# Masked attention on eight cores: how the inputs are laid out and read, the idle products, and the queues of the stores

## The chip, the cores and the metric

One Trainium2 chip, one launch on all eight of its cores. The metric is the device time in microseconds of the slowest core. The cores share nothing: each computes 512 of the 4096 output rows from its own inputs.

## The reference

For x (4096 x 256) and adj (4096 x 4096), all float32:

```python
h = relu(layernorm(x))                      # no scale, no shift
q, k, v = h @ Wq.T + bq, h @ Wk.T + bk, h @ Wv.T + bv
mask = graph_id[:, None] == graph_id[None, :]   # graph_id from ptr (33 borders)
a = where(mask, q @ k.T / 16, 0.0)
scores = (a + adj + adj) * where(mask, 1.0, -1000000.0)
out = x + (softmax(scores, axis=-1) * mask) @ v
```

ptr holds the borders of 32 graphs of 64 rows each, which cover rows 0 to 2047; all rows from 2048 on belong to one graph. So the first half has small graphs, the second half one big one. The kernel compares ptr with those regular borders at run time and takes a general path if it differs; with the inputs given it takes the regular path.

## The kernel before

**Work of a core.** A core has four tiles of 128 rows: two of the big graph (t = 0, 1, "big tiles") and two of small graphs (t = 2, 3). The keys are put in an order of the core's own: first the 2048 rows of the big graph, beginning with the core's own two tiles (xk, 16 tiles of 128 x 256), then the rest. Keys of another graph enter the row's softmax with a factor of a million, so the big tiles need real scores against 2048 keys and only a minimum and an exponential over the other 2048 numbers of adj (the "off" part); a small tile needs scores against its own 128 keys, and minimum and exponentials over all 4096 numbers of its rows.

**Stages.** (1) G = Wq-transposed times Wk on TensorE (L1032), which folds both projections into one, and folded biases (L1041, L1049). (2) Layer norm of xk by groups of 2, 2, 4, 4, 4 tiles, and of the two small tiles: moments on VectorE (L704 to L718), root on GpSimd (L381, L385), normalising with ReLU on ScalarE (L521) or GpSimd (L443). (3) The tiles are turned on TensorE (L1064), rounded to a high part on ScalarE (L536) and a low part on VectorE (L730). (4) Queries from G (L1077), rounded the same way. (5) Scores of the big tiles in four blocks of 512 keys (L1083, L1088), each joined with adj and reduced to a minimum on VectorE (L748). (6) For the off parts a minimum on VectorE (L760), then an exponential on ScalarE (L568); for the scores an exponential (L560). (7) The probabilities are turned (L1119) and multiplied with h (L1139), then with Wv (L1166). (8) Sums, quotient, bias times share of the row inside the graph, and the row x itself are added: bias_step and xo on GpSimd (L425, L429), last sums on VectorE (L843, L852) and on GpSimd (L435).

**What sets the order.** Every engine has its list of instructions, written out by hand, and waits on counting semaphores. All engines read the flag `path` (is ptr regular?) before they go on: a comparison on VectorE (L697, L699), which waits for the load of ptr, and a load of the flag into a register on each engine (L319). Ahead of that TensorE runs WARM = 8 products of a unit matrix, whose result nobody reads (L1027, after GpSimd has built the matrix), and G, which waits for prep_sb.

**Loads.** All but ptr are issued by SyncE in one row (L335 to L351): x group 0, prep (Wq, bq, Wk, bk), x groups 1 to 4, adj block 0, xo (the core's own four tiles of x), adj blocks 1 to 3 (512 columns of both big tiles), the off part of each big tile (1 MB each), WvT, bv_bc, and for the two small tiles first the right half (tile 2, tile 3), then the left half (1 MB each). ScalarE issues ptr. ptr and bv are read spread: every one of the 128 partitions reads the same 132 bytes of ptr, the same 1024 bytes of bv (L499, L347). x_keys lies in HBM as 128 rows of 16 KB, and a load of a group takes 2 or 4 KB of each; adj lies as rows of 16 KB, and a load takes 2 or 8 KB of each. The own two tiles of the big graph are read twice: into xk, where normalising overwrites them, and into xo, which is added at the end.

**Stores.** SyncE issues the four stores of 128 KB in the order 2, 0, 1, 3, each after its out_ready, and waits for all (L353 to L356).

## Time and profile before

| | us |
|---|---|
| time, three runs: median (lowest to highest) | 68.33 (67.89 to 69.31) |
| profiled execution: span of the slowest core (core 2), taken as its own time | 68.8 |
| profiled execution: spans of the eight cores | 62.3 to 68.8 |
| VectorE, busy on core 2 | 47.0 |
| ScalarE, busy | 40.5 |
| GpSimd, busy | 33.5 |
| 12.59 MB moved, mean 183 GB/s | |

The span runs from the core's first instruction to its last. The eight cores run the same list of instructions on different rows, so that what differs between them is when loads land and at which clock TensorE runs. TensorE's busy time (53.2 us) counts overlapping instructions and says little. The times of a view count from the start of that core's span.

### The profile page before, as it was taken

How to read it: one execution, taken by the hardware profiler on the slowest of the kernel's cores; microseconds unless marked ns; L12 is line 12 of the kernel's file. 1: busy time of each engine (PE TensorE's matmuls, PEld its weight loads, DVE VectorE, ACT ScalarE, POOL GpSimd, SP SyncE). 2: the span in 40 equal slices, each digit the busy share in tenths (PEclk: the TensorE clock that was granted, in tenths of full speed). 3: DMA queues.
4: the chain of work that ended last, by engine and by line, in shares of the span. 5: the costliest groups of instructions: out<-in, count | busy, mean ns of one | idle time of the engine just before them, and what ended most of it. 6: DMA issues, size and time to landing. Idle time of an engine off the chain costs nothing.

```text
span 68.8 us, 992 instructions; the slowest of 8 cores (62.3 to 68.8 us)
## 1 busy us (share of the span) xinstructions
PE 53.2 (77%) x278; PEld 45.6 (66%) x278; DVE 47.0 (68%) x148; ACT 40.5 (59%) x80; POOL 33.5 (49%) x58
## 2 busy tenths in 40 slices
PE   0991000999999899999999969999999999991000
PEld 0990000879878596888778848898989999880000
DVE  4400025899430998999796989999989998788000
ACT  0000007247925948976948999999799999802000
POOL 5000000577898208997680095999889000854000
PEclk9999999999999999999999999999999999999955
DMA  0688799999999999868999999510000000002340
GB/s 0 128 114 141 150 279 332 289 363 392 318 320 354 350 349 309 204 121 190 301 310 329 338 348 386 214 43 0 10 0 0 0 0 0 0 10 54 110 160 5
DMA packets 3978, 12.59 MB, mean 183 GB/s; under 512 B 512, under 2 KB 1152, under 8 KB 3200
## 3 DMA queue, kind: packets, MB, share of 16 engines
q1 hardware_dynamic: 3824, 12.46, 59.7%
q8 instruction: 4, 0.07, 0.4%
q14 instruction: 6, 0.05, 0.3%
q10 hardware_dynamic: 144, 0.02, 0.2%
HBM read 11.95 MB, written 0.52 MB: 181 GB/s over the span
## 4 chain that ended last, share of the span: by engine, by line
PE 50%; DMA 16%; ACT 11%; DVE 5%; POOL 4%; issue 4%; SPq 1%; DVEq 0%; POOLq 0%; ACTq 0%
DMA prep_sb<-prep 16%; PE score_bank L1088 11%; PE turn_bank L1139 8%; PE query_bank L1077 7%; PE score_bank L1083 6%; ACT adj_sb L568 6%; PE turn_bank L1064 6%; PE score_bank L1032 6%; PE turn_bank L1119 3%; PE small_bank L1041 2%; POOL xo L429 2%; POOL out_sb L425 1%; PE small_bank L1175 1%; ACT Q_hi L552 1%; ACT diag L573 1%
## 5 line engine op out<-in xcount | busy, mean ns | idle before, releaser
L760 DVE TENSOR_SCALAR_CACHE_REDUCE adj_sb<-adj_sb 128x1024 f32<-128x1024 f32 (+1 forms) x8 | 14.0, 1745 | 0.0
L568 ACT ACTIVATE adj_sb<-adj_sb,off_bound 128x1024 f32<-128x1024 f32 (+1 forms) x8 | 12.6, 1576 | 0.0
L381 POOL TENSOR_TENSOR rstd<-var_eps,half 128x2 f32<-128x2 f32 (+1 forms) x6 | 5.2, 874 | 14.9 <-DVE minus_mean L718 14.9
L1139 PE MATMUL turn_bank<-PT,xk 128*128 128x256 f32 x40 | 9.6, 382 | 0.6 <-DVE PT L858 0.6
L1032 PE MATMUL score_bank<-prep_sb 128*128 128x256 f32 x8 | 3.8, 654 | 6.4 <-DMA prep_sb<-prep 6.4
L1139 PEld LDWEIGHTS turn_bank<-PT,xk 128*128 128x128 f32 x40 | 7.2, 190 | 1.6 <-DVE PT L858 0.8
L521 ACT ACT_TABLE_LOAD x1 | 1.3, 1283 | 10.8 <-DVE path L699 10.8
L1032 PEld LDWEIGHTS score_bank<-prep_sb 128*128 128x128 f32 x8 | 2.5, 332 | 7.3 <-DMA prep_sb<-prep 6.7
L521 ACT ACTIVATE xk<-xk,shift,rstd 128x256 f32<-128x256 f32 x11 | 6.1, 606 | 1.6 <-POOL shift L385 1.6
L704 DVE BATCH_NORM_STATS2 moments<-xk 128x6 f32<-128x256 f32 x16 | 5.7, 414 | 1.2 <-issue 1.0
L748 DVE CUSTOM_DVE_ANT_0 adj_sb<-score_bank,adj_sb 128x512 f32<-128x512 f32 x8 | 5.5, 686 | 1.1 <-PE score_bank L1088 1.1
L536 ACT CAST hT_hi<-turn_bank 128x512 fp32r<-128x512 f32 (+1 forms) x10 | 4.5, 506 | 2.1 <-PE turn_bank L1064 2.0
L1083 PE MATMUL score_bank<-hT_hi,Q_hi 128*128 128x512 f32 x16 | 5.2, 416 | 0.3 <-ACT hT_hi L536 0.3
L1077 PE MATMUL query_bank<-hT,G 128*128 128x256 f32 x16 | 5.3, 492 | 0.0
L1088 PE MATMUL score_bank<-hT_hi,Q_lo 128*128 128x512 f32 x16 | 5.2, 407 | 0.0
L560 ACT ACTIVATE adj_sb<-adj_sb,bound 128x512 f32<-128x512 f32 (+1 forms) x6 | 5.2, 864 | 0.0
L1027 PE MATMUL query_bank<-ident 128*128 128x128 f32 x16 | 3.8, 431 | 1.7 <-POOL ident L365 1.7
L1088 PE MATMUL score_bank<-hT_lo,Q_hi 128*128 128x512 f32 x16 | 5.0, 392 | 0.0
L697 DVE TENSOR_TENSOR ptr_same<-ptr_row,ptr_drawn 128x33 f32<-128x33 int32 x1 | 0.2, 196 | 6.8 <-DMA ptr_row<-ptr 6.8
L1064 PE MATMUL turn_bank<-ident,xk 128*128 128x128 f32 x32 | 4.8, 291 | 0.0
L730 DVE TENSOR_TENSOR hT_lo<-turn_bank,hT_hi 128x256 fp32r<-128x256 f32 (+1 forms) x8 | 4.2, 552 | 0.8 <-ACT hT_hi L536 0.8
L1064 PEld LDWEIGHTS turn_bank<-ident,xk 128*128 128x128 f32 x32 | 4.2, 152 | 0.8 <-issue 0.2
(115 smaller groups left out, 128.1 us busy)
## 6 DMA issues: line engine op xcount, KB each, us to landing
adj_sb<-adj SPq DMA_DIRECT2D x6, 1024.0 KB, 24.0
adj_sb<-adj SPq DMA_DIRECT2D x4, 512.0 KB, 13.3
xk<-x_keys SPq DMA_DIRECT2D x3, 512.0 KB, 10.3
prep_sb<-prep SPq DMA_DIRECT2D x1, 514.0 KB, 10.7
xk<-x_keys SPq DMA_DIRECT2D x2, 256.0 KB, 9.3
xo<-x_own SPq DMA_DIRECT2D x1, 512.0 KB, 11.5
out<-out_sb SPq DMA_DIRECT2D x4, 128.0 KB, 3.2
WvT<-wv_t SPq DMA_DIRECT2D x1, 256.0 KB, 16.5
```

Of the source, the lines that this page charges most:

```text
L381: pool.tensor_tensor(rstd[:, s], var_eps[:, s], half[:, 0:1].broadcast_to([P, len(t)]), ALU.pow).then_inc(rstd_ready, 1)
L521: act.activation(h_tile(t), x_tile(t), ACT.Relu, bias=shift[:, t:t + 1], scale=rstd[:, t:t + 1]).then_inc(h_ready, 1)
L568: act.activation(s, s, ACT.Exp, bias=off_bound[:, t:t + 1], scale=-OFF_SCALE, accum_out=sums[:, t, n:n + 1]).then_inc(off_summed[t], 1)
L704: last = dve.bn_stats(moments[:, i, :], x_tile(i))
L748: dve.tensor_tensor_reduce(a, score_bank[t][:], a, -2.0, BIG, ALU.add, ALU.min, in_min[:, t, c:c + 1]).then_inc(scored[t], 1)
L760: dve.tensor_scalar(a, a, 1.0, None, ALU.mult, ALU.min, accum_out=off_min[:, i, k:k + 1]).then_inc(off_done[i], 1)
L1032: last = pe.matmul(score_bank[0][:, i * D:(i + 1) * D], prep_sb[:, o, W_Q + i * P:W_Q + (i + 1) * P], prep_sb[:, o, W_K:W_K + D], start=(o ...
L1064: last = pe.transpose(turn_bank[g % 2][i][:, cols(k)], h_tile(t)[:, cols(i)], ident[:])
L1077: last = pe.matmul(query_bank[:, j * BW:(j + 1) * BW], G[:, i, cols(j)], hT_32[:, kept, i, 0:BW], start=(i == 0), stop=(i == KD - 1))
L1083: pe.matmul(bank, Q_hi[:, j, q], hT_hi[:, j, keys], start=(j == 0), stop=False)
L1088: last = pe.matmul(bank, a[:, j, q], b[:, j, keys], start=False, stop=(b is hT_lo and j == KD - 1))
L1139: last = pe.matmul(acc_bank[i][:, 0:BW], a[:, k, cols(i)], b[:, k * BW:(k + 1) * BW], start=(p == 0 and k == 0), stop=(p == PAIRS - 1 and ...
```

## The change

Six edits:

1. **ptr and bv are not read spread.** ptr is read once, into one partition (132 bytes); the comparison runs on one partition. bv is copied to 128 rows on the host and joined to Wv: one load of 384 KB, wv_sb, in the place of WvT and bv_bc. The general path reads the spread ptr for itself.
2. **Closed load blocks.** On the host, x_keys and adj are cut into the blocks that the loads take, each of them contiguous in HBM. What lands where in SBUF, and the order of the loads, stay.
3. **Own rows kept.** Normalising writes the own two big tiles to a tile of their own, h_own; xk keeps their x, and the last sums read that. xo is loaded for the two small tiles alone: 256 KB in the place of 512 KB.
4. **Table loaded early.** ScalarE loads its function table behind the issue of ptr, ahead of the wait for the flag.
5. **Idle products from the first clear on.** VectorE clears a tile `warm` as its first instruction. TensorE runs 10 products of it, waits for x group 0, runs 5 more, then waits for prep and the unit matrix.
6. **Stores on two queues.** SyncE issues tiles 2 and 0, ScalarE tiles 3 and 1.

```diff
-        ptr_row = sb("ptr_row", [P, NG], I32)
+        ptr_row = sb("ptr_row", [1, NG], I32)
+            h_own = sb("h_own", [P, BT, D], to=regular)
...
         def h_tile(t):
+            if t < BT:
+                return h_own[:, t, :]
             return xk[:, t, :] if t < KT else h_small[:, t - KT, :]
...
             def load_x(g):
-                s = slice(GROUPS[g][0], GROUPS[g][-1] + 1)
-                sp.dma_start(xk[:, s, :], x_keys[:, s, :]).then_inc(x_in[g], 16)
+                a, n = GROUPS[g][0], len(GROUPS[g])
+                sp.dma_start(xk[:, a:a + n, :], x_keys[a * P * D:(a + n) * P * D].rearrange(
+                    "(p t d) -> p t d", p=P, t=n)).then_inc(x_in[g], 16)
             def load_adj(c):
                 s = slice(c * CH, (c + 1) * CH)
-                sp.dma_start(adj_sb[:, 0:BT, s], adj[0:BT, :, s].rearrange("t p k -> p t k")
-                             ).then_inc(adj_in[c], 16)
+                sp.dma_start(adj_sb[:, 0:BT, s], adj[c * BLOCK:(c + 1) * BLOCK].rearrange(
+                    "(p t k) -> p t k", p=P, t=BT)).then_inc(adj_in[c], 16)
+            def load_rows(n, i, s):
+                a = NC * BLOCK + n * P * H
+                return sp.dma_start(adj_sb[:, i, s], adj[a:a + P * H].rearrange("(p k) -> p k", p=P))
...
-            sp.dma_start(xo[:], x_own).then_inc(own_in, 16)
+            sp.dma_start(xo[:, BT:OT, :], x_small).then_inc(own_in, 16)
...
-            sp.dma_start(WvT[:], wv_t).then_inc(wv_in, 16)
-            sp.dma_start(bv_bc[:], bv.rearrange("(a d) -> a d", a=1).broadcast_to([P, D])
-                         ).then_inc(bv_in, 16)
+                load_rows(t, t, slice(OFF, N)).then_inc(off_in[t], 16)
+            sp.dma_start(wv_sb[:], wv_bv).then_inc(wv_in, 16)
...
-            for t in (*range(BT, OT - 1), *range(BT), OT - 1):
-                sp.wait_ge(out_ready[t], 1)
-                sp.dma_start(out[t], out_sb[:, t, :]).then_inc(stored, 16)
+            sp.wait_ge(out_ready[OT - 2], 1)
+            sp.dma_start(out[OT - 2], out_sb[:, OT - 2, :]).then_inc(stored, 16)
+            sp.wait_ge(out_ready[0], 1)
+            sp.dma_start(out[0], out_sb[:, 0, :]).then_inc(stored, 16)
             sp.wait_ge(stored, OT * 16)
...
                     for t in range(BT):
                         pool.wait_ge(bias_step[t], 1)
-                        pool.tensor_tensor(xo[:, t, :], xo[:, t, :], out_sb[:, t, :], ALU.add
+                        pool.tensor_tensor(xk[:, t, :], xk[:, t, :], out_sb[:, t, :], ALU.add
                                            ).then_inc(sum_step[0], 1)
...
-            act.dma_start(ptr_row[:], ptr.rearrange("(a d) -> a d", a=1).broadcast_to([P, NG])
-                          ).then_inc(ptr_in, 16)
+            act.dma_start(ptr_row[:], ptr.rearrange("(a d) -> a d", a=1)).then_inc(ptr_in, 16)
+            act.preload_act_table(ACT.Exp)
...
                 scale_rows(OT - 1)
+                act.wait_ge(out_ready[OT - 1], 1)
+                act.dma_start(out[OT - 1], out_sb[:, OT - 1, :]).then_inc(stored, 16)
+                act.wait_ge(out_ready[BT - 1], 1)
+                act.dma_start(out[BT - 1], out_sb[:, BT - 1, :]).then_inc(stored, 16)
...
+            dve.memset(warm[:], 0.0).then_inc(warm_clear, 1)
             for mask, _, outside in masks:
...
                     dve.scalar_tensor_tensor(out=out_sb[:, i, :], in0=bank, scalar=scale[:, i:i + 1],
-                                             in1=xo[:, i, :], op0=ALU.mult, op1=ALU.add
+                                             in1=xk[:, i, :], op0=ALU.mult, op1=ALU.add
...
+            pe.wait_ge(warm_clear, 1)
+            for _ in range(WARM):
+                pe.matmul(query_bank[:, 0:P], warm[:], warm[:], start=True, stop=True)
+            pe.wait_ge(x_in[0], 16)
+            for _ in range(WARM_ON):
+                pe.matmul(query_bank[:, 0:P], warm[:], warm[:], start=True, stop=True)
             pe.wait_ge(ident_ready, 3)
-            for _ in range(WARM):
-                pe.matmul(query_bank[:, 0:P], ident[:], ident[:], start=True, stop=True)
-
             pe.wait_ge(prep_in, 16)
```

The order of the instructions at the three places of which the prediction speaks. TensorE at the start of the program, before:

```order
1 L1027 MATMUL query_bank<-ident 128x128 [waits ident_ready]
2 L1027 MATMUL query_bank<-ident 128x128 x7
3 L1032 MATMUL score_bank<-prep_sb 128x256 [waits prep_in]
4 L1032 MATMUL score_bank<-prep_sb 128x256 x3
5 L319 TENSOR_LOAD path [waits path_known]
6 L319 ISA x2
7 L1053 COMPARE_AND_BRANCH
8 L1064 MATMUL turn_bank<-ident,xk 128x128 [waits h_ready]
9 L1064 MATMUL turn_bank<-ident,xk 128x128 x3
```

and after the change (warm is the cleared tile, x_in0 the landing of x group 0):

```order
1 L1053 MATMUL query_bank<-warm 128x128 [waits warm_clear]
2 L1053 MATMUL query_bank<-warm 128x128 x9
3 L1056 MATMUL query_bank<-warm 128x128 [waits x_in0]
4 L1056 MATMUL query_bank<-warm 128x128 x4
5 L1062 MATMUL score_bank<-prep_sb 128x256 [waits prep_in,ident_ready]
6 L1062 MATMUL score_bank<-prep_sb 128x256 x3
7 L331 TENSOR_LOAD path [waits path_known]
8 L331 ISA x2
9 L1083 COMPARE_AND_BRANCH
```

G now stands behind fifteen idle products and behind the landing of x group 0 as well as that of prep.

SyncE's queue from the off parts of adj to its end, before:

```order
8 L345 DMA adj_sb<-adj 128x2048 x2
9 L346 DMA WvT<-wv_t 128x512
10 L347 DMA bv_bc<-bv 128x256
11 L351 DMA adj_sb<-adj 128x2048 x4
12 L355 DMA out<-out_sb 128x256 [waits out_ready2]
13 L355 DMA out<-out_sb 128x256 [waits out_ready0]
14 L355 DMA out<-out_sb 128x256 [waits out_ready1]
15 L355 DMA out<-out_sb 128x256 [waits out_ready3]
```

and after:

```order
8 L350 DMA adj_sb<-adj 128x2048 x2
9 L363 DMA wv_sb<-wv_bv 128x768
10 L350 DMA adj_sb<-adj 128x2048 x4
11 L369 DMA out<-out_sb 128x256 [waits out_ready2]
12 L371 DMA out<-out_sb 128x256 [waits out_ready0]
13 L81 UNCONDITIONAL_BRANCH [waits stored]
```

Two of the four stores and the spread load of bv have left it. The two stores stand at the end of ScalarE's list, whose last rows in the regular path are now:

```order
62 L599 ACTIVATE factor<-lag 128x8 [waits weigh_step]
63 L583 ACTIVATE adj_sb,sums<-adj_sb,off_bound 128x2048 [waits off_ready3]
64 L605 ACTIVATE out_sb<-wv_sb,in_part 128x256 [waits sum_step0,wv_in]
65 L612 ACTIVATE out_sb<-out_sb,scale 128x256 [waits sum_step1,biased1]
66 L672 DMA out<-out_sb 128x256 [waits out_ready3]
67 L674 DMA out<-out_sb 128x256 [waits out_ready1]
```

Nothing stands behind them there; before, row 65 was the last.

## Rows read from the trace of the kernel before

**Rows 1.** Spans and granted clock of the cores, three of eight.

```profile
core 2: 68.8 us, clock 0.974
core 3: 65.0 us, clock 0.980
...
core 7: 62.3 us, clock 0.995
```

**Rows 2.** Chain that ended last, core 2: start us, us, what.

```profile
1.17 10.68 DMA prep_sb<-prep
...
11.90 3.78 PE score_bank L1032 x8
...
18.03 3.31 PE query_bank L1077 x8
...
62.71 0.72 POOL out_sb L435
```

**Rows 3.** Timeline of core 2: start, us, engine, instruction, [idle before it, releaser].

```profile
1.69 3.78 PE L1027 MATMUL query_bank<-ident 128*128 128x128 f32 x16 [1.69 <-POOL ident L365]
...
9.55 0.20 DVE L697 TENSOR_TENSOR ptr_same<-ptr_row,ptr_drawn 128x33 f32<-128x33 int32 x1 [6.81 <-DMA ptr_row<-ptr]
...
10.82 1.28 ACT L521 ACT_TABLE_LOAD   x1 [10.82 <-DVE path L699]
10.99 0.75 DVE L704 BATCH_NORM_STATS2 moments<-xk 128x6 f32<-128x256 f32 x2 [1.02 <-issue]
...
13.42 1.09 ACT L521 ACTIVATE xk<-xk,shift,rstd 128x256 f32<-128x256 f32 x2 [1.32 <-POOL shift L385]
...
44.95 2.27 DVE L760 TENSOR_SCALAR_CACHE_REDUCE adj_sb<-adj_sb 128x2048 f32<-128x2048 f32 x1
```

**Rows 4.** DMA issues of core 2: count, KB each, us from issue to landing.

```profile
bv_bc<-bv SPq DMA_DIRECT2D x1, 128.0 KB, 18.7
ptr_row<-ptr ACTq DMA_DIRECT2D x1, 16.5 KB, 8.8
```

**Rows 5.** Stretches of core 2: busy by engine, granted clock, DMA share, GB/s.

```profile
3.00:5.00 2.00, 2.00 (x11) 2.00 (x11) 0.00 (x0) 0.00 (x0) 0.00 (x0) 1.00 0.91 124
...
11.00:27.00 16.00, 14.82 (x57) 12.04 (x58) 11.63 (x51) 10.16 (x23) 9.73 (x16) 1.00 1.03 341
...
29.00:31.00 2.00, 2.00 (x13) 1.67 (x12) 1.93 (x9) 1.51 (x4) 1.95 (x2) 1.00 0.72 125
```

**Rows 6.** The same of core 3.

```profile
9.00:25.00 16.00, 15.72 (x84) 12.71 (x84) 14.96 (x59) 12.14 (x29) 13.87 (x22) 1.00 1.00 323
...
29.00:31.00 2.00, 2.00 (x12) 1.67 (x11) 1.96 (x6) 0.24 (x1) 0.12 (x1) 1.00 0.96 169
```

**Rows 7.** The same of core 7.

```profile
29.00:31.00 2.00, 2.00 (x10) 1.33 (x9) 1.53 (x5) 1.42 (x3) 2.00 (x2) 1.00 1.05 348
```

**Rows 8.** Chain that ended last, core 3.

```profile
15.37 26.91 DMA adj_sb<-adj
...
42.30 2.29 DVE adj_sb L760 x2
...
59.67 0.72 POOL out_sb L435
```

**Rows 9.** Timeline of TensorE on core 1.

```profile
9.60 3.48 PE L1032 MATMUL score_bank<-prep_sb 128*128 128x256 f32 x8 [4.13 <-DMA prep_sb<-prep]
...
14.30 1.99 PE L1077 MATMUL query_bank<-hT,G 128*128 128x256 f32 x8
```

**Rows 10.** Stretches of core 1; the granted clock is the number before the DMA share.

```profile
10.00:12.00 2.00, 2.00 (x6) 1.54 (x6) 1.90 (x12) 0.68 (x2) 1.18 (x3) 0.50 1.05 369
...
14.00:16.00 2.00, 2.00 (x11) 1.73 (x11) 1.93 (x11) 2.00 (x7) 1.81 (x4) 1.00 0.99 373
```

**Rows 11.** The stores on core 2: ns min/median/max of an issue, and landings.

```profile
L355 SPq DMA_DIRECT2D out<-out_sb x4: 348/430/1907, 62.5 to 65.3; - x4
...
DMA to landing us min/median/max: 2.1/3.2/3.6
```

More of the change, by code:

```diff
@@ L34, with build_program @@
 I32 = mybir.dt.int32
-def build_program(nc, ptr, prep, wv_t, bv, x_keys, x_own, x_rest, adj, row_ids, key_ids, out):
+def build_program(nc, ptr, prep, wv_bv, x_keys, x_small, x_big, x_rest, adj, row_ids, key_ids, out):
     NG = ptr.shape[0]
-    D = x_own.shape[2]
-    KT = x_keys.shape[1]
+    D = x_small.shape[2]
+    KT = x_keys.shape[0] // (P * D)
     H = KT * P
@@ L1314 @@
         xs = x[order]
+        own_adj = adj[rows][:, order]
+        big = own_adj[:own].reshape(-1, P, N)
+        small = own_adj[own:].reshape(-1, P, N)
+        blocks = [big[:, :, c:c + 512].transpose(1, 0, 2) for c in range(0, H, 512)]
+        blocks += [t[:, H:] for t in big]
+        blocks += [t[:, H:] for t in small] + [t[:, :H] for t in small]
         maps.append({
@@ L1317 @@
             "prep": prep,
-            "wv_t": wv_t,
-            "bv": bv,
-            "x_keys": tiles(xs[:H]),
-            "x_own": tiles(x[rows]),
+            "wv_bv": wv_bv,
+            "x_keys": np.concatenate([tiles(xs[P * i:P * j]).ravel() for i, j in (
+                (0, 2), (2, 4), (4, 8), (8, 12), (12, 16))]),
+            "x_small": tiles(x[rows[own:]]),
+            "x_big": tiles(x[rows[:own]]),
             "x_rest": tiles(xs[H + own:]),
-            "adj": np.ascontiguousarray(adj[rows][:, order]).reshape(-1, P, N),
+            "adj": np.concatenate([b.ravel() for b in blocks]),
             "row_ids": np.ascontiguousarray(rows.reshape(-1, P).T),
```

63 lines of the change are left out of this document (37 added, 26 removed).

## The prediction

> **What bounds the kernel now.** I first read the cores' spans: 62.3 to 68.8 us for the same instructions, so 6.5 us hang on when loads land and on TensorE's clock [rows 1]. Then the chain that ended last, of the slowest core and of another.
>
> On core 2 the chain opens with the landing of prep: issued at 1.17, landed 10.68 later. G starts at 11.90 and takes 3.78, the queries end at 18.03 + 3.31 = 21.34, the last sum at 62.71 + 0.72 = 63.43, the span at 68.8 [rows 1, 2]. So 11.9 us pass before the first useful product, the work from the end of the queries to the last sum takes 42.1, the tail behind it 5.4.
>
> On core 3 the chain opens with a load of adj: issued at 15.37 and landed at 42.28, it is the left half of tile 2 (third from the end of SyncE's list). From VectorE's minimum over it at 42.30 to the last sum at 60.39 pass 18.1 us [rows 8]. The landing of the stream of loads is thus the second bound, close behind the first.
>
> The timeline of the start shows three things. The spread load of ptr, 132 bytes per partition, lands after 8.8 us [rows 4]; VectorE stood 6.81 for it, and the moments begin 1.44 after it, at 10.99 [rows 3]. TensorE's idle products end at 1.69 + 3.78 = 5.5, and it stands from there to 11.9. G's 8 records take 3.78 and those of the queries, of equal shape, 3.31; on core 1, in stretches with a granted clock of 0.50 and 1.00 (1.2 and 2.4 GHz), they take 3.48 and 1.99 [rows 9, 10]. Core 2 thus ran at the lower level up to the queries' end, though its clock column reads 1.00 [rows 5]: I go by the durations.
>
> The stretches give the rates. Core 2 moved 124 GB/s while ptr was under way (3 to 5 us), at a DMA share of 0.91, and 341 from 11 to 27. From 29 to 31, inside the 18.7 us in which the spread load of bv was under way, it moved 125; core 3 moved 169 there against 323 from 9 to 25 [rows 4 to 6]. Core 7, the fastest, shows 348 from 29 to 31 [rows 7], though it read bv as well: evidence for a cost of spread reads, not proof.
>
> **The change part by part**, on core 2's own 68.8 us (0.5 above the median of the runs).
>
> *G starts earlier.* ptr becomes one packet; a store alone lands in 2.1 [rows 11], so ptr lands at 0.73 + 2.1 = 2.8, VectorE is through its clears by then, and the flag is known at 3.3. The moments start 1.44 after the landing, 4.3, if x group 0 is there. It and prep are 0.79 MB, 2.4 us at 323 to 341 GB/s; with the latency of 2.1 behind the issue, prep is there at 5.3 to 7 (the upper end for rings that lag). The idle products: 8 took 3.78, 0.47 each at most; ten from 1.1 on end at 5.4 to 5.8, five more at 6.9 if the clock has risen, at 7.9 if not. So the products, not prep, decide: G at 6.9, from 11.90: **-5.0**. The bounds are 0 (prep lands as late as before) and -6.6 (prep at 5.3 with no products ahead of it).
>
> The normalised rows are no later: 13.42 - 10.99 = 2.43 from the moments to ScalarE's first ReLU, and 1.09 for both [rows 3], so done at 7.9, before G ends. The early table load (1.28) saves nothing: it ended at 12.1, and the ReLU waited to 13.42 for GpSimd's shift. Cover gone, it would cost 0.3 in the new order (flag at 4.3, table to 5.7, ReLU at 6.8: still covered). The new clear costs VectorE one memset under waits.
>
> *Higher clock.* With products almost without a gap from 1.1 on, I take the clock as risen when G starts: 1.99 for its shape at the upper level, 3.78 before: -1.8. From G's end (15.68) to the queries' end core 2 took 5.66; core 1, at 1.00, took 16.29 - 13.08 = 3.21 [rows 2, 9]: -2.45. Together **-4.2**; the bounds are 0 and -4.2. Queries end at 6.9 + 2.0 + 3.2 = 12.1.
>
> *Bound by the stream.* From 12.1 the work of 42.1 ends at 54.2, if each load is there. VectorE's minimum over the left half of tile 2 started at 44.95 [rows 3], 23.6 behind the queries, so it is wanted at 35.7. Ahead of and with it 10.6 MB are read (x 2.1, prep 0.53, adj blocks 2.1, xo 0.26, off parts 2.1, wv_sb 0.39, small tiles 3.15). At 323 to 341 GB/s that is 31 to 33 us, from a start near 2.9, plus 1 for rings that lag: 35 to 37, middle 36.3. **+0.6**, with bounds 0 and +5.3 (41.0: as much hole as core 3 had). xo's saved 0.26 MB (0.8 us) is in that.
>
> *Closed blocks.* The packets keep their sizes. The undisturbed rates do not look like a layout that suffers, so I count nothing; the gain or loss of a tenth of the rate would be 3 us of the stream. The Trainium skill, "DMA: Bandwidth & Descriptors", Latency and other measured facts, says that row pitches at large powers of two slow DMA and that tiles should be padded or laid out contiguously; its smallest pitch is 512 KiB, ours is 16 KB. Its "HBM Reference", Access, puts a core's share at about 358 GB/s with both cores of a pair streaming; by that as an estimate the 10.6 MB land at 33.5, the 0.6 goes, and closed blocks could bring no more. Core 2's 341 lies just under it.
>
> *Own rows kept* moves no instruction and changes no size on an engine: 0. bv_in's waits become wv_in's, a load one place earlier: 0.
>
> *Stores.* Of four issues one took 1907 ns against a median of 430, and the last left at 65.33, 1.9 after its tile was ready [rows 11]. The slow one was the third, behind two stores not yet landed. With two on each queue there is no third: ScalarE issues tile 3 at 63.5 and tile 1 by 63.9. **-1.4**, bounds -0.4 and -1.9. The Trainium skill speaks against this: "DMA: Bandwidth & Descriptors", Issuing engines are not separate DMA queues, says that several issuing engines save only sequencer time, usually little. By that the edit would bring -0.4 (one issue of 430 ns less) and the sum would be 1.0 higher. The row of 1907 ns decides for me.
>
> Sum for core 2: 68.8 - 5.0 - 4.2 + 0.6 - 1.4 = 58.8. The metric is the slowest of eight. Phases of the clock and lags of rings still differ by core; I add half of the 2.45 that a late clock costs behind G: **60.0 us**.
>
> **Rivals.**
> (a) *The stream is the bound on the slowest core.* The load of tile 2 lands at 38.5 or later, because the hole has another cause than bv, or the average stays at 300. For: the hole lies on core 3 well behind ptr, and core 7 had none with the same bv. With the tail of 5.4 - 1.4 = 4.0 that is 38.5 + 18.1 + 4.0 = 60.6, up to 63.1 with the hole entire (41.0); I take 61.8.
> (b) *The clock stays low on one core.* If x group 0 lands at 6.5 or later, there is a gap behind the ten products; all fifteen and G run at half: G from 8.6 to 12.3, queries' end 12.3 + 5.66 = 18.0 at the worst, 15.5 where it rises behind G. 15.5 + 42.1 + 4.0 = 61.6 up to 64.1; I take 62.5. For: before, eight products did not raise it on core 2.
> (c) *The spread reads are not what slows the start.* All loads begin at once on eight cores, and 124 GB/s may be that. Then x group 0 and prep land as before, G stays near 11.9, and only part of the clock (-2.0) and the stores (-1.4) count: 65.4.
> (d) *The other side: closed blocks slow the loads.* 16 rings that read one contiguous megabyte could strike the same part of HBM, as in the stretches at 125 [rows 5]. Price: the chain of core 3 with the landing of tile 2 at t ends at t + 18.1 + 4.0. From t = 47.6, an average of 237 GB/s over 10.6 MB, it is above 69.7, slower by 2%; at 225 it gives 72.1. Against: the undisturbed 4 KB and 8 KB packets of before ran at the same rates with either length.
> (e) *No change to speak of*: (c) with a start that is only reshuffled, five idle products ahead of G costing 2.2 where x group 0 lands just ahead of prep: 68.
>
> **How the numbers follow.** Forecast 60.0: 0.46; (a) 0.21; (b) 0.14; (c) 0.12; (d) 0.03; (e) 0.04. About 2% is what a measurement of this kernel can tell from no change. Forecast, (a), (b) and (c) are all more than 2% below 68.33: faster 0.93; (e) within 2%: 0.04; (d) slower: 0.03. The range: the lower end takes all bounds on the good side on the slowest core, 58.8 less 0.6 (stream), 0.5 (stores) and 0.2 (start): 57.5; the upper reaches over (a) and (b), 64.0. Left out are (c), (d), (e), 0.19.
>
> **What would show it.** Right: ptr's wait on VectorE under 1 us; moments by 5; G between 6.5 and 8, with about 2 us for its 8 records; over 300 GB/s from 3 us on and no stretch under 250 before 35; the minimum over tile 2's left half with a wait under 1.5; no store issue over 0.6 us, and a tail of about 4. Wrong: prep landing after 9 without ptr's packets (c); G's start set by the idle products while prep had landed by 5 (the products then cost what they bring); a hole near 29 us (a); 3.5 or more for G and for the queries (b); long packets throughout (d).

## The result and the profile after

| | before | after |
|---|---|---|
| time, four runs each on one chip: median (lowest to highest), us | 68.49 (67.89 to 69.31) | 64.46 (63.81 to 64.98) |
| ratio, 95% interval | | 0.941 (0.928 to 0.954) |
| profiled execution: longest span | 68.8 | 62.7 (its own time 64.61) |
| mean of the eight cores: G starts / takes | 9.23 / 3.69 | 7.25 / 1.96 |
| mean: end of the queries | 16.92 | 12.43 |
| mean: first minimum over an off part | 27.99 | 24.26 |
| mean: last sum | 60.93 | 56.44 |
| mean: from the last sum to the end of the span | 4.53 | 4.39 |

The change brings 4.0 us where 8.3 was forecast, and 64.46 lies just above the range's upper end of 64.0. The rows of the table that are means are read from the timelines of all eight cores. Ratios are to the kernel before on the same chip and count undisturbed executions only, medians and ranges count all, and three of the experiments below had too few undisturbed ones for a ratio. "By the ratios" below means a difference of two ratios, taken of 68.3 us; where their intervals overlap, it is no more than a hint.

The spans after, three of eight; the slowest core is now 6 [rows 1]:

```profile
core 0: 62.6 us, clock 0.989
...
core 3: 59.4 us, clock 1.000
...
core 6: 62.7 us, clock 0.957
```

The start of the timeline of core 2, which answers to [rows 3]:

```profile
1.05 4.64 PE L1053 MATMUL query_bank<-warm 128*128 128x128 f32 x20 [1.05 <-DVE warm L711]
...
2.91 0.18 DVE L723 TENSOR_TENSOR ptr_same<-ptr_row,ptr_drawn 1x33 f32<-1x33 int32 x1
...
4.33 0.75 DVE L730 BATCH_NORM_STATS2 moments<-xk 128x6 f32<-128x256 f32 x2 [1.03 <-DMA xk<-x_keys]
...
6.93 1.90 PE L1062 MATMUL score_bank<-prep_sb 128*128 128x256 f32 x8
...
10.05 1.99 PE L1107 MATMUL query_bank<-hT,G 128*128 128x256 f32 x8
```

The wait of 6.81 for ptr is gone, the moments start at 4.33 (10.99), G at 6.93 (11.90), and both G and the queries take the 1.9 to 2.0 us of the upper level. The stretches of core 2 [rows 5]:

```profile
3.00:5.00 2.00, 2.00 (x11) 2.00 (x11) 0.94 (x4) 0.00 (x0) 0.00 (x0) 1.00 0.96 279
11.00:27.00 16.00, 14.52 (x76) 11.28 (x75) 14.44 (x49) 12.04 (x28) 13.90 (x19) 1.00 1.01 327
29.00:31.00 2.00, 2.00 (x10) 1.70 (x9) 1.44 (x7) 2.00 (x6) 0.00 (x0) 1.00 0.93 315
```

279 GB/s in place of 124, and 315 in place of 125: both holes are filled on this core. What did not go as forecast stands in the chain of core 6, which now opens with another load [rows 2, 8]:

```profile
2.11 8.23 DMA xk<-x_keys
10.37 1.42 DVE moments L730 x4
...
12.54 1.02 POOL rstd L397
13.63 0.21 POOL shift L401
...
14.38 0.82 ACT Q_hi L567 x2
...
15.83 1.61 PE score_bank L1113 x4
...
57.32 0.72 POOL out_sb L450
```

x group 2 lands at 10.34, its moments, root and shift end at 13.84, and only then does ScalarE round the queries, which TensorE had finished at 12.28. ScalarE's and TensorE's timelines of this core, and its stretches, say why and what it costs:

```profile
13.87 0.60 ACT L536 ACTIVATE xk<-xk,shift,rstd 128x256 f32<-128x256 f32 x1 [1.69 <-POOL shift L401]
14.38 0.82 ACT L567 ACTIVATE Q_hi<-query_bank,c_col 128x256 fp32r<-128x256 f32 x2
...
15.83 1.61 PE L1113 MATMUL score_bank<-hT_hi,Q_hi 128*128 128x512 f32 x4 [2.24 <-ACT hT_hi L551]
```

```profile
16.00:17.00 1.00, 1.00 (x4) 0.80 (x4) 1.00 (x4) 0.50 (x2) 1.00 (x2) 0.67 1.02 363
17.00:18.00 1.00, 1.00 (x6) 0.80 (x5) 1.00 (x4) 0.07 (x1) 0.82 (x2) 0.50 1.00 328
```

In ScalarE's list the first tile of x group 2 stands ahead of the queries' rounding; it waits 1.69 for the shift, TensorE behind it 2.24, and then the granted clock falls to 0.50 until 19.7. The first off-part minimum comes 12.4 us behind that shift here, and 11.05 to 11.2 on six of the seven cores whose clock stays at 1.00 there.

Core 0 is as late (span 62.6) for another reason. There the load of tile 2's left half is on its way from 13.43 on and lands at 39.34, and VectorE stands for it:

```profile
13.43 25.91 DMA adj_sb<-adj
39.36 2.29 DVE adj_sb L786 x2
```

```profile
39.36 2.29 DVE L786 TENSOR_SCALAR_CACHE_REDUCE adj_sb<-adj_sb 128x2048 f32<-128x2048 f32 x1 [1.70 <-DMA adj_sb<-adj]
```

Its last sum ends at 57.48, 18.1 behind that landing, as on core 3 before. So two paths end within 0.1 us of each other: on core 6 by x group 2 and the clock, on core 0 by the stream of loads. Of the other cores only core 3 waits for this load, 0.27.

Last, the stores on core 6 [rows 11]:

```profile
L672 ACTq DMA_DIRECT2D out<-out_sb x1: 375/375/375, 58.1 to 58.1; - x1
L674 ACTq DMA_DIRECT2D out<-out_sb x1: 1757/1757/1757, 58.5 to 58.5; - x1
...
DMA to landing us min/median/max: 2.1/2.8/3.8
```

The slow issue is not gone with the third store of a queue; it is now the fourth of all, and the second of its queue.

### The profile page after: what moved, and what is told of

It reads as the page before. It is cut to its first block, busy times and chain, and to the rows that moved or that the text cites. A ratio compares the mean times of both kernels' runs of the same rounds, so it can differ in the third digit from the quotient of the medians.

```text
span 62.7 us, 1021 instructions; the slowest of 8 cores (59.2 to 62.7 us)
## 1 busy us (share of the span) xinstructions
PE 52.9 (84%) x292; PEld 45.8 (73%) x292; DVE 47.2 (75%) x149; ACT 40.5 (65%) x80; POOL 33.4 (53%) x58
## 4 chain that ended last, share of the span: by engine, by line
PE 42%; DMA 13%; ACT 12%; DVE 9%; POOL 7%; issue 6%; SPq 2%; DVEq 0%; POOLq 0%
DMA xk<-x_keys 13%; PE score_bank L1118 13%; PE turn_bank L1169 9%; PE score_bank L1113 7%; ACT adj_sb L583 6%; PE turn_bank L1094 6%; PE turn_bank L1149 3%; PE query_bank L1107 3%; DVE moments L730 2%; POOL xk L444 2%; POOL rstd L397 2%; POOL out_sb L440 2%; PE small_bank L1205 1%; ACT Q_hi L567 1%; SPq L340 1%
## 5 line engine op out<-in xcount | busy, mean ns | idle before, releaser
L1169 PE MATMUL turn_bank<-PT,xk 128*128 128x256 f32 x32 | 7.6, 379 | 0.0
L536 ACT ACTIVATE xk<-xk,shift,rstd 128x256 f32<-128x256 f32 x9 | 5.0, 600 | 3.4 <-POOL shift L401 3.4
L1169 PEld LDWEIGHTS turn_bank<-PT,xk 128*128 128x128 f32 x32 | 5.8, 190 | 0.6
L1118 PE MATMUL score_bank<-hT_hi,Q_lo 128*128 128x512 f32 x16 | 5.7, 437 | 0.0
L1053 PE MATMUL query_bank<-warm 128*128 128x128 f32 x20 | 4.6, 429 | 1.1 <-DVE warm L711 1.1
L1113 PEld LDWEIGHTS score_bank<-hT_hi,Q_hi 128*128 128x128 f32 x16 | 2.8, 197 | 3.5 <-issue 2.6
L1053 PEld LDWEIGHTS query_bank<-warm 128*128 128x128 f32 x20 | 4.3, 331 | 1.0 <-DVE warm L711 1.0
L1149 PE MATMUL turn_bank<-ident,adj_sb 128*128 128x128 f32 x32 | 4.7, 273 | 0.0
L440 POOL TENSOR_SCALAR out_sb<-wv_sb,in_part 128x256 f32<-128x256 f32 x1 | 0.9, 931 | 7.0 <-DVE in_part L853 7.0
L1149 PEld LDWEIGHTS turn_bank<-ident,adj_sb 128*128 128x128 f32 x32 | 3.9, 140 | 0.7
## 6 DMA issues: line engine op xcount, KB each, us to landing
adj_sb<-adj SPq DMA_DIRECT2D x4, 512.0 KB, 13.4
xo<-x_small SPq DMA_DIRECT2D x1, 256.0 KB, 11.7
```

Source lines behind the costliest of these rows:

```text
L1053: pe.matmul(query_bank[:, 0:P], warm[:], warm[:], start=True, stop=True)
L1113: pe.matmul(bank, Q_hi[:, j, q], hT_hi[:, j, keys], start=(j == 0), stop=False)
L1118: last = pe.matmul(bank, a[:, j, q], b[:, j, keys], start=False, stop=(b is hT_lo and j == KD - 1))
L1149: last = pe.transpose(prob_bank[p % 2][:, cols(k * BT + t)], adj_sb[:, t, cols(2 * p + k)], ident[:])
L1169: last = pe.matmul(acc_bank[i][:, 0:BW], a[:, k, cols(i)], b[:, k * BW:(k + 1) * BW], start=(p == 0 and k == 0), stop=(p == PAIRS - 1 and ...
```

## The experiments

The runs came in five sets, each on a chip of its own with runs of the kernel before beside it. Times are medians, lowest and highest in brackets; an event given without a core is the mean over the eight cores of the profiled execution, and "shift 2" is the start of GpSimd's shift of x group 2.

### One part undone

**The changed kernel again.**

> The changed kernel again, as the base of the three runs beside it. It should come out 3.5 to 4.5 us below the kernel before (64.3 to 64.7). The time should lie about 1.9 us above the longest span of its eight cores, and if that holds for the kernel before too, its longest spans are near 66.5 in most executions and the 68.8 of the profiled one was a long draw.

63.61 (62.84 to 64.39), ratio 0.927 (0.917 to 0.937). G at 7.06, queries' end 12.24, first off minimum 24.39, last sum 56.37. It is the base for the next three.

**ptr read spread again.**

```diff
-act.dma_start(ptr_row[:], ptr.rearrange("(a d) -> a d", a=1))
+act.dma_start(ptr_row[:], ptr.rearrange("(a d) -> a d", a=1).broadcast_to([P, NG]))
```

The comparison runs on 128 partitions again as well.

> The changed kernel with ptr read spread again (132 bytes to each of 128 partitions, comparison on 128 partitions); all else stays. Theory A (the spread read of ptr slows the first loads): prep lands 2 to 4 us later, rates from 3 to 7 us fall from about 230 to 110 to 190 GB/s, G starts at 8 to 11 in the place of 7, and 2 to 3 us of the gain are gone: 66.5 to 67.5. Rival (all early loads are slow by themselves, and the closed blocks or the smaller xo made them faster): G starts where it did, only the flag is later; 64.5 to 65.2.

65.80 (65.42 to 67.68), ratio 0.966 (0.954 to 0.977). G at 8.86 and 2.68 long, queries' end 15.59, shift 2 at 14.23. The issue, and a stretch of core 3, where the base moved 179 GB/s:

```profile
ptr_row<-ptr ACTq DMA_DIRECT2D x1, 16.5 KB, 6.2
```

```profile
3.00:5.00 2.00, 2.00 (x11) 2.00 (x11) 0.00 (x0) 0.00 (x0) 0.00 (x0) 1.00 0.24 70
```

By the ratios it is 2.6 us behind the base. So 128 reads of the same 132 bytes, 16.5 KB in all, hold up the loads beside them, and about half of the gain hangs on this one load.

**bv read spread again**, 128 KB, in place of the host's copies.

```diff
-sp.dma_start(wv_sb[:], wv_bv).then_inc(wv_in, 16)
+sp.dma_start(wv_sb[:, 0:KD, :], wv_bv).then_inc(wv_in, 16)
+sp.dma_start(bv_bc, bv.rearrange("(a d) -> a d", a=1).broadcast_to([P, D])).then_inc(bv_in, 16)
```

> The changed kernel with bv read spread again, behind the load of Wv. Theory A (128 reads of the same kilobyte slow all loads beside them): the stretch of 100 to 200 GB/s near 27 to 32 us is back on most cores, the left half of tile 2 lands at 40 to 41 in the place of 36 to 39, and the cores become bound by the stream: 65.5 to 66.5. Rival (the slow stretch came from something else): no slow stretch, 64.5.

65.14 (64.32 to 66.89). The start is as in the base; the stretch of 25 to 27 us on core 3, first here, then in the base:

```profile
25.00:27.00 2.00, 2.00 (x10) 1.55 (x10) 1.69 (x5) 2.00 (x5) 1.24 (x2) 1.00 0.84 132
```

```profile
25.00:27.00 2.00, 2.00 (x10) 1.65 (x10) 1.97 (x4) 2.00 (x5) 1.20 (x3) 1.00 0.99 294
```

The minimum over tile 2's left half starts at 39.17 in place of 37.97, the last sum ends at 57.27 in place of 56.37. The time stays a little under the 65.5 to 66.5 expected. The hole near 29 us of the kernel before [rows 5, 6] was bv.

**The old layout of x and adj** (rows of 16 KB, of which a load takes 2, 4 or 8).

```diff
-sp.dma_start(adj_sb[:, 0:BT, s], adj[c * BLOCK:(c + 1) * BLOCK].rearrange("(p t k) -> p t k", p=P, t=BT))
+sp.dma_start(adj_sb[:, 0:BT, s], adj[0:BT, :, s].rearrange("t p k -> p t k"))
```

> The changed kernel with x_keys and adj in HBM as before (rows of 16 KB of which a load takes 2 to 8 KB); all else stays. Theory (the layout does nothing at this pitch): rates of 320 to 335 GB/s from 9 to 25 us as before, time within 0.5 us of the changed kernel. Rival (closed blocks bring part of the gain): rates lower by a tenth, the stream 3 us later, 65.5 to 66.5.

64.83 (64.14 to 66.39), ratio 0.953 (0.945 to 0.961): 1.2 us behind the base in the median, 1.8 by the ratios. That lies between theory and rival. From 11 to 24 us the mean of the cores is 326 GB/s against 334 in the base (core 3: 319 against 334), from 1 to 7 us 179 against 203, and these early stretches are uneven (core 0 moves 64 from 5 to 7 us, 216 in the base). Shift 2 is 0.6 later and the first off minimum 1.2; but the profiled execution was the longest of its six (66.39), so these two are rather too large.

**A second set, its base:**

> The changed kernel, base of the three beside it: 63.5 to 64.5 us.

63.83 (62.92 to 64.37), ratio 0.928 (0.916 to 0.940).

**The old idle products** (eight, of the unit matrix).

```diff
-for _ in range(WARM): pe.matmul(query_bank[:, 0:P], warm[:], warm[:], ...)
-pe.wait_ge(x_in[0], 16)
-for _ in range(WARM_ON): pe.matmul(query_bank[:, 0:P], warm[:], warm[:], ...)
 pe.wait_ge(ident_ready, 3)
+for _ in range(8): pe.matmul(query_bank[:, 0:P], ident[:], ident[:], ...)
```

> The changed kernel with the idle products as before (8 products of the unit matrix once GpSimd has built it, then the wait for prep). Theory B (the fifteen products raise the clock before G and keep it): without them G's 8 records take about 3.7 us in the place of 2.0 on most cores, the queries end 2 us later, but the cores then wait for x group 2 anyway, so 0.5 to 1.5 us are lost: 64.3 to 65.5. Rival (the idle products only delay G, the chain through x group 2 sets the pace whatever the clock): no loss, 63 to 64.

63.95 (63.80 to 64.16), ratio 0.937 (0.931 to 0.943). G takes 3.28, the queries end 1.56 later (13.57), shift 2 0.13 later, the last sum 0.54 later (56.73 for 56.19), and by the ratios the time is 0.6 later, with intervals that overlap. A third of the delay arrives: what paces behind the queries is mostly something else.

**One queue for the stores.**

```diff
+for t in (*range(BT), OT - 1):
+    sp.wait_ge(out_ready[t], 1)
+    sp.dma_start(out[t], out_sb[:, t, :]).then_inc(stored, 16)
-act.dma_start(out[OT - 1], ...); act.dma_start(out[BT - 1], ...)
```

> The changed kernel with all four stores on SyncE in the old order. Theory C (one slow issue and late landing come from a 16 KB fetch of instructions that blocks one ring, whichever queue issues): the tail from the last sum to the end of the span stays at 3.5 to 5.4 us, time within 0.5 us of the base. Rival (the prediction's: the third store on one queue waits for the first): 1 to 1.4 us are lost.

64.83 (63.36 to 66.38), too wide for a verdict; the tail is 4.44 against the base's 4.27, where single cores have 3.6 to 5.5. The second queue brings some 0.2 at most.

**One tile of group 2 on GpSimd** in place of two, one of group 3 as before.

```diff
-NORM_ON_POOL = (0, 0, 2, 1, 2, 0)
+NORM_ON_POOL = (0, 0, 1, 1, 2, 0)
```

> The changed kernel with one tile of x group 2 normalised on GpSimd in the place of two (ScalarE takes the other). Theory D (behind the queries the pace is set by landing of x group 2, moments, root and GpSimd's normalising, and the root of group 3 queues behind it): the third group's shift comes 1.2 us earlier, VectorE's first minimum over an off part 0.5 to 1.2 us earlier, time 0.5 to 1 us lower. Rival (TensorE's list alone sets the pace): no change or slower by ScalarE's extra 0.6.

64.13 (64.00 to 64.61), ratio 0.940 (0.933 to 0.947). The shift of group 3 comes 1.03 earlier, the first off minimum 0.1 later, still 11.4 behind shift 2; the 0.5 to 1 us expected of theory D are not there. The root of group 3 does not pace.

### What paces behind the queries

**Base of the third set:**

> The changed kernel again, for the chip of this set. 63.6 to 64.5 us. From the shift of x group 2 to the first off-part minimum 11.0 to 11.1 us on cores whose granted clock stays at 1.00 between 14 and 20 us, and 12.2 to 12.5 us on the one or two cores where it falls to 0.50; one of the latter is the slowest or second slowest core.

64.13 (63.31 to 65.42), ratio 0.933 (0.924 to 0.942). In this execution no core lost the clock, so its profile does not show what its longer runs (64.85 and 65.42) had.

**Idle products in TensorE's wait.**

```diff
 spread_weights()
+for _ in range(6):
+    pe.matmul(score_bank[0][:, 0:P], warm[:], warm[:], start=True, stop=True)
 scores_high(0, 0)
```

> Six idle products of 128x128 are put into TensorE's wait for the second group's rounded keys (0.9 to 2.4 us long in the changed kernel). Theory C (clock): TensorE's clock falls to 0.50 on one or two cores because TensorE stands idle there; with the idle products it stays at 1.00 on all eight cores, from the shift of x group 2 to the first off-part minimum it is 11.0 to 11.6 us on every core, and the time is 0.3 to 1.0 us below the changed kernel beside it. Rival N (not TensorE's own idleness): the clock still falls on one or two cores and the time is within 0.3 us of it. Rival B (in the way): where the wait was under 1.4 us, the idle products delay the scores by up to 0.5 us, and since these cores are not the slowest, the time doesn't show it.

63.67 (63.41 to 63.95), ratio 0.937 (0.931 to 0.944). TensorE's timeline on core 3:

```profile
13.71 1.50 PE L1216 MATMUL score_bank<-warm 128*128 128x128 f32 x12
15.02 1.16 PE L1113 MATMUL score_bank<-hT_hi,Q_hi 128*128 128x512 f32 x4
```

The clock stays at 1.00 on all eight cores from 11 to 24 us, and from shift 2 to the first off minimum it is 11.0 to 11.7. That is what theory C asks for, but the base's own profile shows it too. Nor does the time decide: the median is 0.46 lower, by the ratios it is 0.3 higher (0.937 against 0.933, with intervals that overlap), and the last sum stands at 56.03 (55.95). Whether these products hold the clock is not shown by this run.

**ScalarE takes the queries first.**

```diff
-normalise(2, slice(0, 1))
 act.wait_ge(w_ready, 1)
 take_query(0, Q_hi, q_hi_ready)
 round_turned(1)
 take_spread()
-normalise(2, slice(1, None))
+normalise(2)
```

> ScalarE takes the queries and rounds the second group before it normalises the first tile of x group 2 (in the changed kernel that tile's activation stands ahead and waits for the shift, up to 2.0 us). Theory S (the shift of x group 2 and GpSimd's normalising behind it pace the work): the first score products start 0.8 to 1.5 us earlier, but the turning of group 2 still starts at the shift + 3.0 to 3.1 us, because GpSimd's two tiles and their maximum end there; from the shift to the first off-part minimum stays 11.0 to 11.1 us on undisturbed cores. Time within 0.4 us of the changed kernel beside it. Rival Q (ScalarE's order paces): the first off-part minimum comes 0.8 us or more earlier on all cores, and the time falls by 0.8 us or more.

62.95 (62.70 to 63.58), ratio 0.928 (0.920 to 0.937): 1.2 below the base in the median, but 0.3 by the ratios, which is within the 0.4 of theory S and within the noise. The timeline of core 0, ScalarE and then TensorE:

```profile
13.07 0.84 ACT L567 ACTIVATE Q_hi<-query_bank,c_col 128x256 fp32r<-128x256 f32 x2 [0.53 <-PE query_bank L1106]
```

```profile
14.55 1.17 PE L1112 MATMUL score_bank<-hT_hi,Q_hi 128*128 128x512 f32 x4 [0.27 <-ACT hT_hi L551]
16.24 1.07 PE L1093 MATMUL turn_bank<-ident,xk 128*128 128x128 f32 x8 [0.53 <-ACT xk L536]
```

The wait ahead of the scores is 0.27, but the turning of group 2 still starts 3.10 behind shift 2 (13.14), and the first off minimum 11.0 to 11.6: theory S held. The first wait, in which the clock was lost elsewhere, is gone (0.6 to 2.0 us on the cores of the base, 0.27 to 0.28 here), and no core has a stretch at 0.50 between 11 and 24 us; the base's profile had none either.

**x group 3 loaded ahead of group 2.**

```diff
-for g in range(1, SMALL):
+for g in (1, 3, 2, 4):
     load_x(g)
```

> x group 3 is loaded ahead of x group 2 (512 KB each), so group 2 lands later by about 1.6 us (512 KB at the 310 to 330 GB/s of that stretch) and nothing else of the kernel is touched. Theory S: the shift of x group 2 comes 1.4 to 1.8 us later (at 14.3 to 14.8 us in the mean), from it to the first off-part minimum it stays 11.0 to 11.6 us, so the minimum, the last sum and the time are later by 1.3 to 2.0 us (65.2 to 66.2). Rival Q (the queries' end paces, as it did in the kernel before, where the minimum came 11.1 us behind it): the first off-part minimum moves by under 0.5 us.

66.24 (65.85 to 67.60), ratio 0.976 (0.966 to 0.985). Shift 2 is 2.0 later (14.78), the first off minimum 3.3 (27.18), though the queries end where they did (12.13). The path is the one theory S names, but the delay is larger than its 1.3 to 2.0 us, by the clock. TensorE on core 7, then on core 2, and a stretch of core 7:

```profile
17.39 2.04 PE L1113 MATMUL score_bank<-hT_hi,Q_hi 128*128 128x512 f32 x4 [3.89 <-ACT hT_hi L551]
```

```profile
16.13 1.17 PE L1113 MATMUL score_bank<-hT_hi,Q_hi 128*128 128x512 f32 x4 [3.52 <-ACT hT_hi L551]
```

```profile
17.00:19.00 2.00, 1.61 (x4) 1.35 (x5) 2.00 (x7) 1.07 (x4) 2.00 (x2) 0.50 1.03 336
```

The waits are 2.8 to 4.1 us, and seven of eight cores lose the clock; their distance from shift 2 to the first off minimum is 12.1 to 13.4. Core 2, which stood 3.52, kept it, and has 11.09. The shift of x group 2 paces, and a wait of TensorE there costs a second time, by the clock, on most but not all cores.

### Where the tail comes from

**The untaken branch left out** (on all four engines the general path).

```diff
-with act.Else():
-    take_G()
-    ...
```

> The branch for other group borders is left out on all four engines that have one (it isn't executed with these inputs); all that is executed stays. In the changed kernel the store issue of ScalarE that comes last takes 0.8 to 1.8 us and the end of the span comes 4.2 to 4.6 us behind the last sum (mean of the cores); beside these stores lie instruction fetches of the profile's queues q8 and q14. Theory F (fetch): the fetches are of the code that stands behind the untaken branch; without it they are gone or earlier, no store issue is over 0.6 us, the tail is 3.0 to 3.6 us, and the time is 0.8 to 1.4 us below the changed kernel (62.5 to 63.3). Rival R (the stores themselves are slow, four at once): the issue of 0.8 to 1.8 us and the tail of 4.2 to 4.6 us stay, and the time is within 0.4 us of it.

62.62 (62.42 to 64.19), ratio 0.911 (0.897 to 0.926); e16 further below, which behaves like the bases, has 0.928 on the same chip. The tail is 2.82 on the mean, shorter than even the 3.0 expected, and no fourth issue is slow; core 6:

```profile
L667 ACTq DMA_DIRECT2D out<-out_sb x1: 445/445/445, 58.1 to 58.1; - x1
```

The DMA queues of core 6 from 50 us on, first of this kernel, then of the changed kernel (the third set's base):

```profile
q1 hardware_dynamic: 288, 0.26, 3.8%
q10 hardware_dynamic: 288, 0.26, 3.8%
q14 instruction: 1, 0.01, 0.1%
```

```profile
q8 instruction: 2, 0.03, 0.9%
q14 instruction: 3, 0.02, 0.5%
```

The two fetches of 16 KB (q8) and two of the three of 8 KB (q14) are gone, and ScalarE's two stores land 1.8 us behind their issue in place of 3.5. The Trainium skill, "Advanced Engine Details and Errata", ISA Cache, gives an instruction cache of two lines of 16 KB. The fetches of q8 have that size, those of q14 half of it. The part outside the span grew from 1.85 to 2.2 us, so the time fell a little less than the tail.

**The branches exchanged**: the general path first, the executed one last; everything is kept.

```diff
-with act.If(regular_ptr(act)):      # regular path
-with act.Else():                    # general path
+with act.If(other_ptr(act)):        # general path
+with act.Else():                    # regular path
```

> The changed kernel with its two branches exchanged on all four engines: the general path stands first, the path that is executed last, so that no code is jumped over behind it; all of it is computed. Theory F (the 16 KB fetches of q8 beside the stores are of the code behind the untaken branch): as without that branch, the fourth store issue takes 0.4 to 0.5 us and the tail is 2.7 to 3.1 us; the jump is now at the start, and costs nothing, if its fetches end before prep lands, or delays G by up to 1 us, if not. Time 62.4 to 63.6. Rival J (the jump only moves the cost): G starts over 1 us later than 7.3 us or the early loads are under 200 GB/s, and the time is within 0.4 us of the changed kernel (63.7 to 64.5).

69.21 (68.84 to 69.91), ratio 1.017 (1.009 to 1.025): slower than before, 5 to 6 us above the changed kernel on the other chips, and outside of both expectations. The tail is as theory F has it (2.82, fourth issue 449 to 461 ns on all cores). The start is not. VectorE on core 4, and the queue of fetches between 9 and 13 us there (between 3 and 9 us there is none):

```profile
12.51 0.75 DVE L827 BATCH_NORM_STATS2 moments<-xk 128x6 f32<-128x256 f32 x2 [9.21 <-issue]
```

```profile
q14 instruction: 3, 0.02, 6.0%
```

The flag is known at 3.3 as ever, and then VectorE stands to 12.5, and nothing of ScalarE or GpSimd runs before that either. x group 0 is there long before (the moments start at 4.33 in the changed kernel), and the profile names no wait; what happens just ahead of the end of the stand are the three fetches, which on this core don't start before 9 us (on core 3 one of four lies earlier), while the loads that SyncE has issued are under way. On the eight cores VectorE stands 7.6 to 9.2 us, and on core 4 the granted clock is 0.50 from 12 to 22 us. G itself is on time (6.1 to 7.3), since it stands ahead of the jump. So the place of the untaken branch is worth 1.6 us of tail in the one order and a stand of about 8 us at the start in the other; that the fetches of its neighbours are the means is read from their times.

**The same with the orders of e15:**

> Exchanged branches, and ScalarE's and GpSimd's order of the run before (queries and rounding ahead of x group 2; one tile of groups 2 and 3 on GpSimd). If the two gains are of different places (the tail, and the stretch from 12 to 20 us), they add: no stretch at a clock of 0.50 between 12 and 20 us, tail 2.7 to 3.1 us, time 61.5 to 62.2, below both kernels. If they are not independent, or the jump costs at the start, 62.4 to 63.0.

70.60 (70.46 to 70.97), ratio 1.040 (1.035 to 1.045): the same stand of 7.4 to 8.7 us, and outside of both expectations as well. Whether the two gains add could not be seen.

### The rest

**Only the spread reads removed from the kernel before.**

```diff
-act.dma_start(ptr_row[:], ptr.rearrange("(a d) -> a d", a=1).broadcast_to([P, NG])
+act.dma_start(ptr_row[:], ptr.rearrange("(a d) -> a d", a=1)).then_inc(ptr_in, 16)
...
-sp.dma_start(WvT[:], wv_t).then_inc(wv_in, 16)
-sp.dma_start(bv_bc[:], bv.rearrange("(a d) -> a d", a=1).broadcast_to([P, D])
+sp.dma_start(wv_sb[:], wv_bv).then_inc(wv_in, 16)
```

> The kernel before with one part of the change alone: the borders are read into one partition and the bias comes, repeated on the host, with Wv. Theory P: this part carries most of the gain, since the loads of the first microseconds and those of 27 to 33 us run at the full rate: G starts 1.3 to 2.0 us earlier than in the kernel before, and the time is 2.0 to 3.0 us below it (ratio 0.955 to 0.970). Rival O (the closed blocks or the idle products carry as much): under 1.2 us, ratio over 0.98.

65.20 (64.18 to 65.36) against 68.71: 3.5 us, a little over the expectation. G starts at 6.98 (9.23 before), and the last sum ends at 57.49, 3.4 earlier than before (60.93) where the whole change brings 4.5 (56.44): most of the gain.

**Both orders together.**

```diff
 (ScalarE as in e11)
-NORM_ON_POOL = (0, 0, 2, 1, 2, 0)
+NORM_ON_POOL = (0, 0, 1, 1, 2, 0)
```

> The changed order of ScalarE (queries and rounding ahead of the first tile of x group 2), and GpSimd normalises one tile of x group 2 and one of group 3, ScalarE three of each. Theory S: GpSimd's 2.7 us behind the shift of group 2 (two tiles and their maximum) are what the turning of that group waits for; with one tile they are 1.6 us, and ScalarE's three tiles, which end some 3.0 us behind the shift, take their place, so that the first off-part minimum is 10.3 to 11.0 us behind the shift of group 2, no core has a stretch at a clock of 0.50 between 12 and 20 us, and the time is 0 to 0.6 us below the changed order alone (62.3 to 63.0). Rival V (VectorE's split of the first group, which starts behind the moments of x group 3, paces): 11.0 to 11.1 us as before, and the same time as with the changed order alone.

62.95 (62.68 to 63.20), ratio 0.917 (0.906 to 0.928), and in the mean 10.7 from shift 2 to the first off minimum (e11: 11.15): with ScalarE's order changed GpSimd's second tile seems to pace, by 0.4 in one profile each. The profiled spans are 58.7 to 61.1. By the ratios it is the fastest version that keeps the general path; whether it beats e11 can't be told, as they ran on different chips and the intervals overlap.

**The own rows loaded as well** (256 KB more between adj blocks 0 and 1).

> The own rows of x (256 KB) are loaded once more, as in the kernel before, between the first and the second block of adj; nobody waits for them. Theory L (after x the loads have slack, since VectorE paces): the left half of tile 2 lands 0.8 us later, the first off-part minimum stays, the minimum of that half moves by 0 to 0.4 us in the mean, and the time by 0 to 0.4 us. Rival K (the loads bound the changed kernel): the minimum of that half, the last sum and the time are all 0.8 us later.

63.72 (63.26 to 64.55), ratio 0.928 (0.909 to 0.947), like the bases (0.927 to 0.933). The minimum over tile 2's left half starts at 38.18 (bases 37.55 to 37.97), and five cores wait for its load, 0.2 to 1.1 us, where in each base two do, 0.15 to 1.0. So most cores have slack against the stream, but little of it; keeping the own rows brings at most some tenths.

## Why the prediction was wrong

**The base: 68.8 is a span, not a time.** The longest span and the time differ by 1.75 to 1.95 us in every run of both kernels. The sum led to a span and was compared with times: 1.9 of the 4.5 us missing. That it was not seen comes from the draw: in other executions the longest span of the kernel before was mostly 65.7 to 67.4, so 68.8 happened to look like the median time.

**The work behind the queries.** The sum took core 2, whose queries ended at 21.34, and behind them "the work of 42.1". The mean of the cores was 16.92 and 44.0. A core that is late finds its loads landed; one that is early waits. After the change it was again 44.0 in the mean, and 45.8 on the slowest core, whose last sum came at 58.04 in place of the forecast's 56.0: 2.0 more of the miss. The gain of 4.5 us up to the queries' end did reach the last sum in the mean (60.93 to 56.44), by two terms of 0.8 that cancel: more wait between queries and first off minimum (11.07, then 11.83), less behind it.

**G starts earlier** (-5.0, to 6.9): right as to the moment, 7.25 in the mean. The gain on the mean core was 2.0, since before it started at 9.23 there.

**Higher clock** (-4.2): it did what was said, G 1.96 and the queries' end at 12.43 for 12.1. But it is worth little (e6: some 0.6 of the time, 0.5 of the last sum), because a later event took over: the shift of x group 2, which had been covered (15.22, with the queries at 16.92) and now lies behind the queries (12.92). This event is missing from the prediction, which let everything behind the queries follow them; it is the step that failed. e12 shows it, with queries on time and everything behind shift 2 late by 2 to 3 us; e11 shows that ScalarE's place for the queries does not carry it, and e15 hints at GpSimd's tiles. Rival (b) named the clock, but as a matter of the start. What happened was a new wait, and the clock lost in it on one core of eight in the profiled execution. The range was missed although rivals (a) and (b) both lie in it: each came true on one core, and both were reckoned from the same base, so the 1.9 is missing from them too.

**Bound by the stream** (+0.6, left half of tile 2 at 36.3): its minimum starts at 36.8 to 39.5. With off parts from 24.3 on it is VectorE's own list that leads there on six of the eight cores. On core 0 rival (a) did occur: landing at 39.34, 18.1 to the last sum at 57.48, with a tail of 5.12 a span of 62.6. The cause was not a hole near 29 us (308 GB/s from 29 to 31) but its other one, a low average: 10.6 MB from 2.9 to 39.34 are 291 GB/s, with 220 to 288 from 5 to 9 us. The estimate of 33.5 went by the 358 GB/s that the Trainium skill gives in "HBM Reference", Specifications (TRN2); core 0 did not meet it. That the holes were the spread reads was right (e2, e3), and rival (c) falls.

**Closed blocks** (0): 1.2 us in the median, 1.8 by the ratios (e4). Rows of 2 to 8 KB at a pitch of 16 KB read worse than the same bytes in one piece, by an eighth from 1 to 7 us and by 2% from 11 to 24; the early loss weighs more, as x group 2 is among the first loads. The rule quoted from the Trainium skill pointed that way; I had read its smallest pitch as a bound.

**Own rows, table, wait for bv** (0): e16 agrees for the rows; the other two were not tried alone.

**Stores** (-1.4): -0.1 (4.53 to 4.39), -0.2 by e7. The row of 1907 ns was read as the third store waiting for the first two of its queue. With two stores to a queue the slow issue (0.8 to 1.8 us) was still there, and it went with the code of the untaken branch (e13: 445 to 452 ns) or with its place (e17: 449 to 461); beside it went the fetches of instructions. The rule of the Trainium skill that was cited against the edit, "DMA: Bandwidth & Descriptors", Issuing engines are not separate DMA queues, had it right, and its sum of 1.0 more would have been the better one. The measured -0.1 agrees with it. On core 6 the tail is 4.66 for the forecast's 4.0: the last 0.7 of the miss.

So 4.5 = 1.9 (outside the span, in this execution) + 2.0 (the last sum on the slowest core) + 0.7 (tail), less 0.15 between the profiled execution's 64.61 and the median. The direction, and that the spread reads were the main cost, were right. Mending the wait on core 6 alone would not have brought the forecast: core 0 ends 0.1 behind it by the stream.

## What to carry to other kernels

Before a sum, subtract the longest span from the time in several runs, and check a chain's length on the mean core as well as the slowest: what a late core does not wait for, an early one will. When an event is moved up by several microseconds, list what was covered by it (here x group 2's shift, 1.7 us ahead of the queries' end) and what stands ahead of its consumer in the lists of the other engines. A read that fetches the same few bytes into every partition costs the loads beside it far more than its own bytes; copy on the host, or read once.

## What the runs showed of the hardware

- 128 reads of the same 132 bytes took 5.3 to 8.8 us (all cores of the kernel before and of e2) and left a core 43 to 156 GB/s in the stretches of 1 to 3 and 3 to 5 us (e2), where the base moves 119 to 286.
- Instruction fetches ride beside the data. By their shares one of 16 KB takes 1.0 to 1.7 us; beside four stores of 128 KB they come with an issue of 0.8 to 1.8 us in place of 0.45 on every core of the changed kernel's profile, and a tail 1.6 us longer. In repeats some cores have the fetches and the long tail (e1, core 6: 4.33) with an issue of 0.45, so the slow issue is not the whole of it. Beside queued loads three fetches of 8 KB first start at 9 us on one core, 5.7 us after the flag is known, and VectorE stands 7.6 to 9.2 us; that the stand is the wait for these fetches is read from their times, and no run isolates it. Where the code of an untaken branch stands is a matter of microseconds.
- Waits of TensorE of 1.6 to 2.6 us behind the queries cost some cores the upper clock for the next 3 to 4 us, while others kept it after waits of up to 2.2 us. After waits of 2.8 to 4.1 us (e12) seven of eight lost it, for 3 to 7 us; the eighth, after 3.5 us, kept it. What decides it for a core stays open.
- From the longest span to the time it is 1.85 us, and 2.2 when the untaken branches are left out; why it grows was not tried.
